# A graph layer that reads its adjacency matrix in two passes: first pass by rows and columns in turn instead of row by row, with partial products kept by ScalarE and added by GpSimd

## The edit

The first reading takes row 0, then column 0 and row 1 in turn, then column 1 and row 2, and so on: within column k a tile below the diagonal (to be summed and multiplied) alternates with a tile of row k+1 (to be summed only). Products are made column by column (`PRODUCT`). Because neighbouring products now belong to different rows, PE no longer accumulates a row in PSUM: each product is copied out by ACT (`keep_product`), for column 0 into its row of the result, for the other 28 into one or two places `part`, from which POOL adds it to the row. DVE sums each tile by itself: the two halves added, folded once, and two adds of 1024 into an accumulator of the tile's row (`sum_tile`), since eight rows are now open at once. Row sums of row k+1 are made by PE between the two halves of a late product of column k (`SUMS_IN`). Diagonal tiles but the last go to a place of their own (`park`), all other tiles through a ring of four halves, that is two tiles; the diagonals of the last two rows are read last in their column. The second reading gets four raw slots instead of three, and its first rows are taken in the order 5, 6, 4, ..., 0. The load of x moves behind the second tile.

```diff
-    SLOTS = 7
+    SLOTS = 4
+    def first_reading():
+        tiles = [(0, gg) for gg in range(1, SUPERS)] + [(0, 0)]
+        for k in range(SUPERS - 1):
+            down_k = [(ii, k) for ii in range(k + 1, SUPERS)]
+            along = [(k + 1, gg) for gg in range(k + 2, SUPERS)] + [(k + 1, k + 1)]
+            if len(along) > 2:
+                tiles += along[:2]
+                along = along[2:]
+                while along:
+                    tiles += [down_k.pop(0), along.pop(0)]
+                tiles += down_k
+            else:
+                tiles += along[:-1] + down_k + along[-1:]
+        return tiles
+    SUMS_IN = [None] + [(SUPERS - 2, k - 1) if k < SUPERS - 2 else (SUPERS - 1, k - 1) for k in range(1, SUPERS)]
+    PRODUCT = [(0, 0)]
+    for k in range(SUPERS - 1):
+        PRODUCT += [(ii, k) for ii in range(k + 1, SUPERS)] + [(k + 1, k + 1)]
+    def parked(n):
+        return TILE[n][0] == TILE[n][1] < SUPERS - 1
 @block.sync
-            sp.dma_start(y1[:, :], x_in).then_inc(s_x, 16)
+            def tile_used(n, h):
+                free = [(s_summed, n + 1)]
+                if TILE[n] in PRODUCT_NO:
+                    free.append((s_prod_half, low_done(PRODUCT_NO[TILE[n]], h)))
+                return free
             for n in range(TILES1):
+                if n == 2:
+                    sp.dma_start(y1[:, :], x_in).then_inc(s_x, 16)
+                ii, gg = TILE[n]
                 for h in range(2):
+                    free = []
+                    if parked(n):
+                        if ii > 0:
+                            free = tile_used(TILE_NO[ii - 1, ii - 1], h)
+                    elif RING_NO[n] >= SLOTS // 2:
+                        free = tile_used(ring_tiles[RING_NO[n] - SLOTS // 2], h)
+                    load_half(n, ii, gg, h, tile_half(n, h), free)
             for k, j in high_tiles():
                 for h in range(2):
                     v = row_start(k) + j * 2 + h
-                    free = [(s_prod_half, v + (2 * LOW - 2))]
+                    free = [(s_prod_half, high_done(v - SLOTS))] if v >= SLOTS else tile_used(ring_tiles[v // 2 - 2], h)
 @block.gpsimd
+            for p in ADDED:
+                ii, gg = PRODUCT[p]
+                pool.wait_ge(s_low, p + 1)
+                if gg > 1:
+                    pool.wait_ge(s_low_added, ADD_NO[ii, gg - 1] + 1)
+                target = conv1_t[:, ii * SB:(ii + 1) * SB]
+                nc.gpsimd.tensor_tensor(target, target, part[product_place(p)][:, :], ALU.add).then_inc(s_low_added, 1)
 @block.scalar
-            def keep_row(ii):
+            def keep_product(p):
+                ii = PRODUCT[p][0]
+                act.wait_ge(s_prod_half, low_done(p, 1))
+                to = conv1_t[:, ii * SB:(ii + 1) * SB]
+                if p in ADDED:
+                    to = part[product_place(p)][:, :]
+                    if place_used(p):
+                        act.wait_ge(s_low_added, place_used(p))
+                nc.scalar.copy(to, prod_ps[:, p % 2 * SB:(p % 2 + 1) * SB]).then_inc(s_low, 1)
 @block.vector
+            def sum_tile(n):
+                ii = TILE[n][0]
+                for h in range(2):
+                    dve.wait_ge(s_tile[h], n * 16 + 16)
+                if n > 0:
+                    dve.wait_ge(s_acc, n)
+                nc.vector.tensor_tensor(half_sum[:, :], tile_half(n, 0), tile_half(n, 1), ALU.add).then_inc(s_summed, 1)
+                dve.wait_ge(s_summed, n + 1)
+                nc.vector.tensor_tensor(half_sum[:, :2 * SB], half_sum[:, :2 * SB], half_sum[:, 2 * SB:],
+                                        ALU.add).then_inc(s_fold, 1)
+                dve.wait_ge(s_fold, n + 1)
+                if n == FIRST_OF[ii]:
+                    ...
+                else:
+                    nc.vector.tensor_tensor(acc[ii][:, :], acc[ii][:, :], half_sum[:, :SB], ALU.add
+                                            ).then_inc(s_acc_half, 1)
+                    ...
+                    nc.vector.tensor_tensor(acc[ii][:, :], acc[ii][:, :], half_sum[:, SB:2 * SB], ALU.add
+                                            ).then_inc(s_acc, 1)
+            def finish_row(ii):
+                dve.wait_ge(s_root, ii + 1)
+                nc.vector.reciprocal(d1[:, ii * PER:(ii + 1) * PER], small[:, 1, :]).then_inc(s_d, 1)
+                ...
+                nc.vector.tensor_tensor(v, v, d1[:, ii * PER:(ii + 1) * PER].unsqueeze(2).to_broadcast([P, PER, F]),
+                                        ALU.mult).then_inc(s_y1, 1)
+            for n in range(TILES1):
+                sum_tile(n)
+                for k in range(SUPERS - 1):
+                    if n == LAST_OF[k] + (k < SUPERS - 2):
+                        ...
+                        finish_row(k)
 @block.tensor
+            row_sums(0)
+            for p in range(LOW):
+                if p == LOW - 1:
+                    transpose_d()
+                low_half(p, 0)
+                for k in range(1, SUPERS):
+                    if PRODUCT[p] == SUMS_IN[k]:
+                        row_sums(k)
+                low_half(p, 1)
```

More of the change, by code:

```diff
@@ L56, in row_start, with down, right_of @@
+    PRODUCT_NO = {tile: p for p, tile in enumerate(PRODUCT)}
+    def parked(n):
+        return TILE[n][0] == TILE[n][1] < SUPERS - 1
+    RING_NO, ring_tiles = {}, []
+    for n in range(TILES1):
+        if not parked(n):
+            RING_NO[n] = len(ring_tiles)
+            ring_tiles.append(n)
+    def down(k):
+        return k and SUPERS - 1 - k if k > 2 else (SUPERS - 1, SUPERS - 3, SUPERS - 2)[k]
+    def right_of(k):
+        return SUPERS - 1 - down(k)
     def row_start(k):
-        return k * (k - 1)
+        return sum(2 * right_of(i) for i in range(k))
@@ L65, in resnorm_graph_kernel, with product_place, place_used, low_done @@
+    def product_place(p):
+        return int(p > PRODUCT_NO[2, 2] and ADD_NO[PRODUCT[p]] % 2)
+    def place_used(p):
+        return max((ADD_NO[PRODUCT[i]] + 1 for i in ADDED if i < p and product_place(i) == product_place(p)), default=0)
+    def low_done(p, h):
+        return 2 * p + h + 1
+    def high_done(v):
+        return 2 * LOW + v + 1
     d_row = nc.dram_tensor("d_row", (BLOCKS, P), fp32).ap()
@@ L498, in upper_half @@
                     nc.scalar.copy(upper_slot(v, q * 2 * SB, 2 * SB), whole_slot(v, q * 2 * SB, 2 * SB)).then_inc(s_upper, 1)
-            for ii in range(SUPERS - 1):
-                root(ii)
-                keep_row(ii)
-            root(SUPERS - 1)
+            root(0)
+            for p in range(LOW - 1):
+                for k in range(1, SUPERS):
+                    if PRODUCT[p] == SUMS_IN[k]:
+                        root(k)
+                    if PRODUCT[p] == (k, k) and k > 2:
+                        upper_y(k)
+                keep_product(p)
             upper_y(SUPERS - 1)
@@ L641, in _ @@
+            for n in range(TILES1):
+                sum_tile(n)
+                for k in range(SUPERS - 1):
+                    if n == LAST_OF[k] + (k < SUPERS - 2):
+                        if k == 0:
+                            dve.wait_ge(s_x, 16)
+                        finish_row(k)
             last = SUPERS - 1
-            finish_rows(last)
-            dve.wait_ge(s_dall, 1)
-            nc.vector.tensor_copy(rows_t[:, 0, :], rows_ps).then_inc(s_drows, 1)
+            finish_row(last)
@@ L961, in high_pass @@
                             start=j == 0 and h == 0 and i == 0 and b == 0,
-                            stop=j == k - 1 and h == 1 and i == 2 and b == HALF - 1)
+                            stop=j == right_of(k) - 1 and h == 1 and i == 2 and b == HALF - 1)
                 return last
```

264 lines of the change are left out of this document (124 added, 140 removed).

## What the kernel has to compute

```python
d = 1.0 / sqrt(sum(adj, axis=-1))             # row sums of adj
z = leaky_relu((d[:, None] * (adj @ (d[:, None] * x))) @ W1 + b1, 0.1)
```

## Where the time went without the edit

| | us |
|---|---|
| median of 3 runs (lowest, highest) | 2910.25 (2906.97, 2911.89) |
| profiled execution, its own time | 2901.78 |
| its span, first to last instruction | 2900.0 |
| PE busy | 2568.4 (89%) |
| DVE busy | 2220.6 (77%) |
| ACT busy | 1014.5 (35%) |
| POOL busy | 818.6 (28%) |

### One profiled run, no edit

The page is one execution under the profiler, slowest core; times in us unless marked ns, Lnnn a source line. Parts: engine busy times, 40 slices in busy tenths (PEclk is TensorE's granted clock), DMA queues, the critical chain, the costliest instruction groups (busy, mean ns, idle before and its releaser), DMA issues.

```text
span 2900.0 us, 24329 instructions
## 1 busy us (share of the span) xinstructions
PE 2568.4 (89%) x9604; PEld 1601.7 (55%) x9604; DVE 2220.6 (77%) x780; ACT 1014.5 (35%) x1144; POOL 818.6 (28%) x710
## 2 busy tenths in 40 slices
PE   0246689999999997778999999999999989999998
PEld 0122334444578875555777777777777734444443
DVE  5888888776578885999999999999999932454334
ACT  0000000000366664445676767676667600000000
POOL 0000000000000000002555555555555507765500
PEclk9877889999999998999999999999999999999999
DMA  9999999888589992002334343434343399999984
GB/s 404 398 391 405 414 389 396 335 325 308 214 315 355 364 363 78 0 1 87 112 119 123 120 130 111 131 118 129 114 126 119 106 355 372 356 354 333 342 330 149
DMA packets 95488, 702.73 MB, mean 242 GB/s; under 512 B 12716, under 2 KB 26076, under 8 KB 61980
## 3 DMA queue, kind: packets, MB, share of 16 engines
q1 hardware_dynamic: 85884, 680.13, 62.4%
q0 software_dynamic: 9504, 21.22, 2.3%
HBM read 692.83 MB, written 8.47 MB: 242 GB/s over the span
## 4 chain that ended last, share of the span: by engine, by line
PE 59%; ACT 2%; DMA 2%; DVE 1%; SPq 0%; issue 0%; POOL 0%; DVEq 0%
PE score_ps L1006 26%; PE prod_ps L891 17%; PE prod_ps L1034 10%; PE score_ps L999 3%; PE prod_ps L959 2%; ACT scores_even L563 1%; ACT scores_odd L563 1%; DMA late_ring<-adj_tiles 1%; PE score_ps L1072 1%; PE score_ps L1063 0%; DMA whole_ring<-adj_tiles 0%; DMA y_rows<-x_y 0%; SPq L371 0%; PE score_ps L950 0%; PE score_ps L941 0%
## 5 line engine op out<-in xcount | busy, mean ns | idle before, releaser
L423 POOL TENSOR_TENSOR lower_quarters<-quarters,upper_piece 128x512 fp32r<-128x512 f32 x416 | 530.4, 1297 | 416.6 <-ACT upper_piece L537 416.6
L891 PE MATMUL prod_ps<-ring,y 128*128 128x512 f32 x1152 | 518.2, 613 | 113.8 <-DMA ring<-adj_tiles 91.2
L620 DVE TENSOR_TENSOR col_acc<-col_acc,ring 128x4096 f32<-128x4096 f32 x112 | 495.6, 4425 | 119.4 <-DMA ring<-adj_tiles 118.3
L891 PEld LDWEIGHTS prod_ps<-ring,y 128*128 128x128 f32 x1152 | 226.1, 198 | 399.2 <-issue 375.7
L891 PE MATMUL prod_ps<-late_ring,y_late 128*128 128x512 f32 x1024 | 443.7, 594 | 3.1 <-DMA late_ring<-adj_tiles 3.1
L1006 PE MATMUL score_ps<-z_h 128*128 128x512 f32 x1024 | 347.8, 421 | 0.0
L563 ACT COPY scores_even<-score_ps 128x1024 f32<-128x1024 f32 x256 | 259.8, 1015 | 220.0 <-PE score_ps L1006 219.9
L563 ACT COPY scores_odd<-score_ps 128x1024 f32<-128x1024 f32 x256 | 259.8, 1015 | 210.7 <-PE score_ps L1006 210.7
L891 PEld LDWEIGHTS prod_ps<-late_ring,y_late 128*128 128x128 f32 x1024 | 194.3, 191 | 242.4 <-issue 240.3
L1006 PE MATMUL score_ps<-z_l,z_h 128*128 128x512 f32 x1024 | 321.8, 396 | 0.0
L1006 PE MATMUL score_ps<-z_h,z_l 128*128 128x512 f32 x1024 | 316.3, 390 | 0.0
(11 more groups left out here) (112 smaller groups left out, 2239.4 us busy)
## 6 DMA issues: line engine op xcount, KB each, us to landing
ring<-adj_tiles SPq DMA_DIRECT2D x128, 2048.0 KB, 9.7
late_ring<-adj_tiles SPq DMA_DIRECT2D x76, 2048.0 KB, 9.2
whole_ring<-adj_tiles SPq DMA_DIRECT2D x56, 2048.0 KB, 8.4
quarters<-adj_tiles SPq DMA_DIRECT2D x208, 512.0 KB, 4.0
x_y<-x_part SPq DMA_DIRECT2D x12, 512.0 KB, 3.9
y<-x_part SPq DMA_DIRECT2D x1, 4096.0 KB, 13.3
work<-d_row POOLq DMA_DIRECT2D x8, 512.0 KB, 8.4
y_rows<-x_y SPq DMA_DIRECT2D x8, 512.0 KB, 5.4
```

What stands on the lines that cost most here:

```text
L423: nc.gpsimd.tensor_tensor(lower_quarters[:, b, at_c], quarters[:, b, at_c], upper_pieces[i % UP][:, :].bitcast(fp32), ALU.subtract).then_i ...
L620: nc.vector.tensor_tensor(col_acc[:, :], col_acc[:, :], ring_slot(n, h), ALU.add).then_inc(s_summed, 1)
L891: last = nc.tensor.matmul(prod_ps[:, ds((m % 2) * SB + c * BANK, BANK)], stationary(b), moving(b * SB + c * BANK), start=start and b == 0, ...
```

## Forecast, written ahead of the run

DMA bounds the early first reading, PE the late rows and second reading. Products ending 26 us earlier plus 4 us in the second reading take the profiled 2901.8 to 2872, median 2880 us (2845 to 2912).

## On the chip

The edit saved 1.3% of the run time.

The changed kernel takes 2872.16 us (median of four runs, 2868.29 to 2876.23), the kernel before 2910.29 (four runs, 2906.97 to 2911.89): the ratio is 0.9871, 95% interval 0.9852 to 0.9890, 38 us or 1.3% faster. The forecast was 2880 (2845 to 2912). The profiled executions are 2901.78 and 2868.29 us, their spans 2900.0 and 2866.4; all that follows is read from these two.

| | before | after | difference | forecast |
|---|---|---|---|---|
| end of the first reading's products | 767.54 | 744.05 | -23.5 | -26 |
| second reading (start of its first matmul to end of its last) | 343.1 | 335.8 | -7.3 | -4 |
| from there to the first matmul of the distances | 22.7 | 20.9 | -1.8 | 0 |
| all the rest | | | -1.0 | 0 |

The account below looks back on a forecast made before the run.

Parts of the forecast that it names:

- The start: First reading: y1 of group 0 exists at 113 us; slots of (1,0) are freed late, 10 us of stream lost.
- The column changes: Each new column: three products in a row, (6,k-1), (7,k-1), (k,k), hold slots; 5.9 us lost, 30 us at five columns.
- POOL's adds: First reading: each add costs DVE 1.91 us, 1.0 us on some 20 pairs to (6,6), 20 us (0 to 33).
- the rival that they cost nothing: First reading: adds cost DVE nothing, or stacked products less; 50 to 70 us faster, 2840 to 2860; chance 0.25.
- the one of 4.43: Alternation after column 0: each add costs DVE a long pass, 4.43 us; 20 us slower, 2930; chance 0.13.
- DVE's cover: First reading: DVE's 9.32 us per tile hides under the 9.78 us transfer, 0.46 us to spare; y1 scalings take from it.
- The sum to (6,6): First reading: (6,6) lands at 660 us without a stop elsewhere, plus 20 for POOL's adds: 680 us (660 to 693).
- the third rival: Small ring: each slot's second half 1.5 us late after a cold start, 20 pairs cost 30 us more, 2910; chance 0.10.
- The signs of being wrong: Alternation DMA under 400 GB/s, DVE's mean pass up over 1 us per tile, or second reading not under 343 us.
- The tail: From (6,6)'s landing to the end of the first reading's products: 61 us, so they end at 741 us, 26 earlier.
- The second reading: Second reading, 343 us before: the fourth slot can shorten waits for landing; 4 us gained (0 to 12).
- the first rival: First reading: adds free, (6,6) at 660, or 640 if half the column losses are bridged; 2840 to 2860; chance 0.25.

Follow-up runs that it names:

- dve_warm_tail: Changed kernel with the 28 adds on DVE, (6,6) read before (7,5), and constant matmuls behind products below the diagonal up to column 4; 2850.25 us, 0.9794 of before.
- adds_small: Changed kernel with POOL adding only 8 of 1024 columns, the rest of those sums left out; 2859.47 us, 0.9839 of before.

## Afterwards

### Why the prediction was right

- **The start.** y1 of group 0 at 113 us forecast, first product at 114.47. The forecast 10 us of stopped stream were about 9: from 110 to 160 us DMA ran at 355 instead of 429 GB/s.
- **The column changes.** 30 us forecast, 5.9 at each of five; in the changed kernel only the first shows. There the sums of (7,0) and (2,1) start at 243.75 and 278.92, 35.2 us for three tiles that need 29.3: 5.8 us. At the other four DVE is behind the stream, and a late transfer costs nothing. The place was wrong too. The forecast lost the time behind three products in a row, the diagonal last. In dve_warm_tail the sums of (7,0) and (2,1) start at 244.44 and 279.12, 5.3 us lost, and all of it before the sum of (2,4), at the two products before the diagonal, which hold slots; the diagonal lies in a place of its own. The loads that the forecast saw held, the halves of (3,1) for the slots of (2,1), go out at 284.00 and 289.06 us, 4.9 and 5.1 us behind the loads before them where a transfer takes 4.89: in step. The step that failed is the one that counts "three products in a row" from the landing of (k,k). That the two slots are the cause is read from issue times; no run with more slots tested it.
- **POOL's adds.** 1.91 us each charged, 2.03 measured where DVE has no time to spare, and pairs of 20.55 forecast, 20.8 measured; the rival that they cost nothing is out, and so is the one of 4.43. But the term was 20 us, and DVE cost about twice that. From (2,1) to (6,6) its 37 sums take 400.4 us where the transfers need 361.9: 38.5 us. Of the 18.5 us between, 8.6 are the adds themselves (23 in this stretch at 2.03, 46.8 us, for 20 at 1.91) and 5.8 are four scalings of y1: the forecast says that these use up DVE's cover and then spends the whole cover on the adds. The rest is short gaps.
- **The sum to (6,6).** 680 us forecast for its landing; it landed at about 674, and DVE took it up at 679.3. That the forecast comes so near the second figure is luck: 38.5 us for the 20 of POOL's adds and 5.8 for the 30 of the column changes nearly cancel. The two terms don't add, they overlap. For the same reason removing the adds gives 9 us: below DVE lie the column changes and the third rival's late second half.
- **The signs of being wrong.** Two that the forecast set are met in part, and both point at DVE: DMA ran at 409 GB/s from 300 to 360 us but at 392 from 300 to 680, under its 400; and DVE's passes grew by 1.26 us per tile from (2,1) to (6,6) and by 0.92 over all tiles summed from 100 us to there, on either side of its bound of 1. The second reading did get shorter than 343 us.
- **The tail.** 61 us forecast, 64.8 measured from DVE's start on (6,6) (679.3 to 744.05). The forecast took the row sums of row 6 and the half behind them at 1.8 and 6.9 us; after 8.82 us of waiting they took 3.57 and 8.99, 3.8 us more, all of the difference.
- **The second reading.** 4 us forecast, 7.3 measured, inside its bounds (0 to 12). The term was sized by the named waits. Against before, idle time of PE fell by 1.9 us and its busy time, with as many instructions, by 5.4: the matmuls after a wait are slower as well (granted clock 0.99 before, 1.00 after), which the waits by name do not hold.

The span fell by 33.6 us instead of 30: 2.5 less in the first reading, 3.3 more in the second, 2.8 behind it that no term named. The other 4 us between 2872 and 2880 are scatter: the profiled execution after lies 3.9 us below its median, the one before 8.5. Two figures of the forecast don't follow from its own terms: half the column losses are 15 us, so the first rival's 640 should be 645, and the bounds that it names (0 to 33 for POOL's adds, 0 to 12 for the second reading) give 2852 to 2897 and not 2867 to 2900.

### What to carry to other kernels

An add given to an idle POOL was not free here, where DVE streams two SBUF operands: each cost DVE 2.03 us of the 2.34 that POOL's shortest add takes, more than the 1.22 of the same add on DVE. Make that comparison before work is moved. When several limits of a loop lie within some per cent, the gain of removing one is only the distance to the next; look up that next one before the edit is priced, and do not add the prices of limits that overlap. A sum that comes out right can hide two terms that are wrong, so check the terms one by one. Before a stalled transfer is put down to the last work ahead of it, match each issue's time with the end of the instruction that freed its slot.

### What was not expected

- The block between DVE and POOL chains: one add lasted 6.44 us where the shortest takes 2.34, and a DVE pass of 1.225 us took up to 3.40.
- A PE wait of some 4 us costs more than itself: in adds_small the products behind it took 16.8 to 17.0 us instead of 13.9 (granted clock 0.50 at their start, from 295 to 300 us). 3.73 us of useless matmuls behind each of 15 products bought 4 us in all.
